# Attention's product with V in two column tiles, the softmax sums in four, and their inverse spread by DMA

**Trace summary.** One profiled execution on the slowest core, in us unless ns is written; L12 is line 12 of the kernel. 1 busy time (PEld: TensorE's weight loads), 2 busy tenths in 40 slices (PEclk: granted clock), 3 DMA queues, 4 the chain that ended last, 5 costly groups with the idle time before them and its releaser, 6 DMA issues.

```text
span 1867.1 us, 31771 instructions; the slowest of 8 cores (1846.9 to 1867.1 us)
## 1 busy us (share of the span) xinstructions
PE 1669.4 (89%) x9292; PEld 767.7 (41%) x9456; DVE 1025.6 (55%) x1891; ACT 1282.9 (69%) x1543; POOL 86.3 (5%) x136
## 2 busy tenths in 40 slices
PE   5999998998989989999999999989888988897665
PEld 2444444433544323344434444543344334432443
DVE  3233336835693657473584653864577446834455
ACT  1455676788778867766565547888777887797343
POOL 2000000011000000000000010000100010000001
PEclk9999999999999999999999999999999999998778
DMA  9621145573423381223122223322433242322444
GB/s 157 148 52 30 45 89 127 124 167 109 127 86 91 97 174 32 77 73 93 44 67 70 69 80 119 91 81 84 137 90 90 85 126 84 91 80 68 133 127 147
DMA packets 92786, 180.35 MB, mean 97 GB/s; under 512 B 9680, under 2 KB 17872, under 8 KB 92624
## 3 DMA queue, kind: packets, MB, share of 16 engines
q1 hardware_dynamic: 66960, 121.67, 21.9%
q0 software_dynamic: 25664, 56.63, 14.5%
HBM read 169.88 MB, written 31.46 MB: 108 GB/s over the span
## 4 chain that ended last, share of the span: by engine, by line
PE 65%; DVE 11%; ACT 9%; issue 8%; DMA 6%; POOL 0%; DVEq 0%; ACTq 0%; SPq 0%; POOLq 0%
PE psg L547 35%; PE pspva L547 10%; PE pspvb L547 9%; PE psa L547 6%; PE psb L547 5%; ACT pb L673 4%; DMA outT<-y 3%; DMA xtb<-xT 2%; DVE sb L860 1%; ACT sg L703 1%; ACT sg L701 1%; DVE sa L842 1%; DMA wsc<-wr 1%; DVE sf L892 1%; DVE xka L870 1%
## 5 line engine op out<-in xcount | busy, mean ns | idle before, releaser
L673 ACT ACTIVATE pb<-psa 128x1024 bf16<-128x1024 f32 x512 | 522.4, 1020 | 395.8 <-PE psa L547 389.2
L673 ACT ACTIVATE pb<-psb 128x1024 bf16<-128x1024 f32 x512 | 521.2, 1018 | 0.0
L547 PE MATMUL psg<-xtb,wr 128*128 128x512 bf16 (+1 forms) x1447 | 350.0, 377 | 34.1 <-DMA xtb<-xT 15.9
L547 PE MATMUL pspva<-pb,vtb 128*128 128x512 bf16 x940 | 294.8, 388 | 25.6 <-DVE ta L795 12.3
L547 PE MATMUL pspvb<-pb,vtb 128*128 128x512 bf16 x999 | 304.5, 385 | 1.2 <-issue 0.2
L547 PEld LDWEIGHTS psg<-xtb,wr 128*128 128x128 bf16 x1472 | 144.9, 100 | 201.8 <-issue 49.3
L547 PE MATMUL psa<-qtb,ktb 64*128 64x512 bf16 x1024 | 201.2, 389 | 26.8 <-ACT pb L673 25.2
L547 PE MATMUL psb<-qtb,ktb 64*128 64x512 bf16 x1024 | 198.0, 381 | 21.6 <-ACT pb L673 19.1
L547 PE MATMUL psg<-xra,wr 128*128 128x512 bf16 (+1 forms) x688 | 156.4, 364 | 18.2 <-ACT sg L701 12.7
L547 PEld LDWEIGHTS pspvb<-pb,vtb 128*128 128x128 bf16 x1024 | 100.2, 99 | 127.0 <-issue 11.6
L547 PE MATMUL psg<-aba,wr 128*128 128x256 bf16 (+1 forms) x892 | 130.9, 296 | 14.7 <-DMA wr<-wsc 4.9
(11 more groups left out here) (54 smaller groups left out, 1490.8 us busy)
## 6 DMA issues: line engine op xcount, KB each, us to landing
wr<-wsc SPq DMA_DIRECT2D x408, 256.0 KB, 2.7
y<-xT POOLq DMA_DIRECT2D x32, 512.0 KB, 5.3
wr<-wts POOLq DMA_DIRECT2D x56, 256.0 KB, 4.8
wsc<-wr SPq DMA_DIRECT2D x56, 256.0 KB, 3.4
outT<-y POOLq DMA_DIRECT2D x28, 512.0 KB, 5.3
xtb<-xT POOLq DMA_DIRECT2D x8, 1024.0 KB, 28.9
outT<-y POOLq DMA_DIRECT2D x8, 256.0 KB, 3.2
musb<-mus SPq DMA_DIRECT2D x1, 9.0 KB, 1.6
```

The costliest lines, as they stand in the source:

```text
L547: return pe.matmul(out, lhsT, rhs, start=start, stop=stop, tile_position=tp, skip_group_check=True)
L673: act.activation(PB[:, pb + 1024 * e:pb + 1024 * (e + 1)], SQ[e][:, :], AF.Exp, scale=SCALE).then_inc(exp_done, 1)
```

**Old kernel.**

| what | value |
|---|---|
| time, median of 3 runs | 1869.57 us (1863.26 to 1872.52) |
| the profiled execution's own time | 1868.7 us |
| its span, slowest core | 1867.1 us |
| TensorE busy | 1669.4 us (89%) |
| ScalarE busy | 1282.9 us (69%) |
| VectorE busy | 1025.6 us (55%) |
| chain that ended last | PE 65%, DVE 11%, ACT 9%, issue 8%, DMA 6% |
| TensorE, ScalarE, VectorE busy in 1300 to 1500 us | 181.8, 159.0, 119.4 us of 200 |
| the 1024 exponentials | 1043.6 us of ScalarE |
| TensorE's waits for ScalarE's exponentials (psa, psb) | 25.2 and 19.1 us |
| granted TensorE clock, mean of the core | 0.970 |

**Task.**

```python
# attention of one sequence, 16 heads of 64, 2048 queries and keys
q = einsum('bsm,hmd->bhsd', x, kernel[0]); k = einsum(..., kernel[1]); v = einsum(..., kernel[2])
scores = einsum('bhsd,bhtd->bhst', q, k) * (1 / 65536)
attn = softmax(scores, axis=-1)
out = einsum('bhst,bhtd->bhsd', attn, v)        # then the product with WO
x = layernorm(x + attention)
# feed-forward: r = sigmoid(xr W_r), k = relu(xk W_k)^2, r * (k W_v)
x = layernorm(x + feed_forward)
```

**Change tried.** V is kept without the columns of ones. For each key tile, P does two matmuls with 64 columns of V, one for each head, in column tiles at 0 and 64 of one bank (PV), and then four matmuls with 32 columns of ones in column tiles at 0, 32, 64 and 96 of another bank (DS), each over 256 columns of pb: a head and a half of the queries. ScalarE reads the sums from PSUM as 128x256, and eight DMAs from the SyncE queue carry the inverse from the 32 partitions of a tile to the 64 partitions of its head. VectorE does one copy and one product of 128x512 in place of two of each.

```diff
-VW = 192
+VW = 128
...
-        now["pe"] = max(now["pe"], at["exp", u, b]) + 0.98
+        now["pe"] = max(now["pe"], at["exp", u, b]) + 0.85
...
-            at["pv"] = dve(now["pe"], 1.4)
-            at["rec", u, hp] = act(at["pv"], 1.85)
+            at["pv"] = dve(now["pe"], 0.7)
+            at["rec", u, hp] = act(now["pe"], 1.0) + 3.0
...
-            later.append((("NM", u, hp), need, 1.4))
+            later.append((("NM", u, hp), need, 0.7))
...
-                        for half, pv in ((0, PVA), (1, PVB)):
-                            if j == 0 and heads:
-                                pe.wait_ge(pvb_ev if half else pva_ev, heads)
-                            for e in range(2):
-                                kt = 2 * j + e
-                                c = (kt * NHP + hp) * VW + 64 * half
-                                last = mm(pv[:, :], VTB[:, c:c + 128],
-                                          PB[:, pb + 1024 * e + 512 * half:pb + 1024 * e + 512 * half + 512],
-                                          kt == 0, kt == NKT - 1)
+                        if j == 0 and heads:
+                            pe.wait_ge(pv_ev, heads)
+
+                        for e in range(2):
+                            kt = 2 * j + e
+                            for c in range(2):
+                                v = (kt * NHP + hp) * VW + 64 * c
+                                w = pb + 1024 * e + 512 * c
+                                mm(PV[64 * c:64 * c + 64, :], VTB[:, v:v + 64], PB[:, w:w + 512],
+                                   kt == 0, kt == NKT - 1, tp=(0, 64 * c))
+
+                        if j == 0 and heads:
+                            pe.wait_ge(ds_ev, heads)
+                        for e in range(2):
+                            kt = 2 * j + e
+                            for c in range(4):
+                                w = pb + 1024 * e + 256 * c
+                                last = mm(DS[32 * c:32 * c + 32, 0:256], ONE[:, :], PB[:, w:w + 256],
+                                          kt == 0, kt == NKT - 1, tp=(0, 32 * c))
                         last.then_inc(P_mm, 1)
...
                     elif kind == "N":
-                        i = n[tok] % 2
+                        act.wait_ge(P_mm, n["P", tok[1], tok[2] * JB + JB - 1])
                         if n[tok] > 1:
-                            act.wait_ge(norm_done, n[tok] - 1)
-                        act.wait_ge(pva_ev, n[tok])
-                        act.activation(DN[0:64, :], TA[i][64:128, :], AF.Ln)
-                        act.wait_ge(pvb_ev, n[tok])
-                        act.activation(DN[64:128, :], TB[i][0:64, :], AF.Ln).then_inc(a_step, 1)
-                        step += 1
-                        act.wait_ge(a_step, step)
-                        act.activation(DN[:, :], DN[:, :], AF.Exp, scale=-1.0).then_inc(rec_done, 1)
+                            act.wait_ge(rec_done, n[tok] - 1)
+                        act.activation(LD[:, :], DS[:, 0:256], AF.Ln).then_inc(ds_ev, 1)
+                        if n[tok] > 2:
+                            act.wait_ge(dn_in[n[tok] % 2], 8 * 16 * ((n[tok] - 1) // 2))
+                        act.wait_ge(ds_ev, n[tok])
+                        act.activation(RC[n[tok] % 2][:, :], LD[:, :], AF.Exp, scale=-1.0).then_inc(rec_done, 1)
...
                     elif kind == "NM":
...
-                        dve.wait_ge(rec_done, n["N", u, hp])
+                        g = n["N", u, hp]
+                        dve.wait_ge(dn_in[g % 2], 8 * 16 * ((g + 1) // 2))
+                        dve.wait_ge(pv_ev, g)
...
+                def spread(u, hp):
+
+                    g = n["N", u, hp]
+                    sp.wait_ge(rec_done, g)
+                    if g > 2:
+                        sp.wait_ge(norm_done, g - 2)
+                    for c in range(4):
+                        for r in range(2):
+                            p0, w = 64 * (c // 2) + 32 * r, 256 * (c % 2)
+                            sp.dma_start(DN[g % 2][p0:p0 + 32, w:w + 256],
+                                         RC[g % 2][32 * c:32 * c + 32, :]).then_inc(dn_in[g % 2], 16)
...
                 for tok in order:
+                    if tok[0] == "N":
+                        held.append((tok[1], tok[2]))
+                    elif held and (tok[0] == "S" or tok == ("NM",) + held[0]):
+                        spread(*held.pop(0))
```

More of the change, by code:

```diff
@@ L469, in build_nc @@
         TA = [sbt("ta0", [128, QT], F32), sbt("ta1", [128, QT], F32)]
-        TB = [sbt("tb0", [128, QT], F32), sbt("tb1", [128, QT], F32)]
-        DN = sbt("dn", [128, QT], F32)
+        DN = [sbt("dn0", [128, QT], F32), sbt("dn1", [128, QT], F32)]
+        LD = sbt("ld", [128, 256], F32)
+        RC = [sbt("rc0", [128, 256], F32), sbt("rc1", [128, 256], F32)]
         SF = sbt("sf", [128, QT], F32)
@@ L477, in build_nc @@
         ONES = sbt("ones", [128, 128], BF16)
+        ONE = sbt("one", [128, 32], BF16)
         MUS = sbt("musb", [128, 18], F32)
         SQ = [pst("psa", [128, 1024]), pst("psb", [128, 1024])]
-        PVA = pst("pspva", [128, 512])
-        PVB = pst("pspvb", [128, 512])
+        PV = pst("pspv", [128, 512])
+        DS = pst("psds", [128, 512])
         BANK = [pst("psg0", [128, 512]), pst("psg1", [128, 512])]
@@ L492, in build_nc @@
         wsc_out = [sem(f"wsc_out{i}") for i in range(NR)]
+        dn_in = [sem("dn_in0"), sem("dn_in1")]
         mm_done = {kind: sem(f"{kind}_mm") for kind in GROUPS}
@@ L497, in build_nc @@
         exp_done, R_ev, R_done = sem("exp_done"), sem("R_ev"), sem("R_done")
-        rec_done, rstd_done, a_step = sem("rec_done"), sem("rstd_done"), sem("a_step")
+        ds_ev, rec_done, rstd_done, a_step = sem("ds_ev"), sem("rec_done"), sem("rstd_done"), sem("a_step")
         sq_done, scaled_done = sem("sq_done"), sem("scaled_done")
@@ L504, in build_nc @@
         mean_ev, var_ev = sem("mean_ev"), sem("var_ev")
-        pva_ev, pvb_ev, norm_done = sem("pva_ev"), sem("pvb_ev"), sem("norm_done")
+        pv_ev, norm_done = sem("pv_ev"), sem("norm_done")
         ysq_done, y2sq_done, apply_done = sem("ysq_done"), sem("y2sq_done"), sem("apply_done")
@@ L744, in _ @@
                 own(dve.memset(ONES[:, :], 1.0 / 1024.0))
-                own(dve.memset(bass.AP(VTB, 64, [[NKT * NHP * VW, 128], [VW, NKT * NHP], [1, 64]]), 1.0))
+                own(dve.memset(ONE[:, :], 1.0))
                 settle()
@@ L781, in _ @@
                         src = BANK[place[tok]]
-                        dve.tensor_copy(
-                            bass.AP(VTB, c, [[NKT * NHP * VW, 128], [VW, 2], [128, 2], [1, 64]]),
-                            src[:, 0:256].rearrange("p (a b c) -> p a b c", a=2, b=2)).then_inc(V_ev, 1)
+                        dve.tensor_copy(VTB[:, c:c + 256], src[:, 0:256]).then_inc(V_ev, 1)
                     elif kind == "Q":
@@ L794, in _ @@
                         dve.wait_ge(P_mm, n["P", u, hp * JB + JB - 1])
-                        dve.tensor_copy(TA[i][:, :], PVA[:, :]).then_inc(pva_ev, 1)
-                        dve.tensor_copy(TB[i][:, :], PVB[:, :]).then_inc(pvb_ev, 1)
+                        if n[tok] > 2:
+                            dve.wait_ge(norm_done, n[tok] - 2)
+                        dve.tensor_copy(TA[i][:, :], PV[:, :]).then_inc(pv_ev, 1)
                     elif kind == "NM":
                         _, u, hp = tok
-                        i = n["N", u, hp] % 2
-                        dve.wait_ge(rec_done, n["N", u, hp])
+                        g = n["N", u, hp]
+                        dve.wait_ge(dn_in[g % 2], 8 * 16 * ((g + 1) // 2))
+                        dve.wait_ge(pv_ev, g)
                         if u:
                             dve.wait_ge(mm_done["WO"], n["WO", u - 1, 7, 1 if u - 1 in SPLIT else FULL])
-                        dve.tensor_tensor(ABA[0:64, hp * QT:(hp + 1) * QT], TA[i][0:64, :], DN[0:64, :], ALU.mult)
-                        dve.tensor_tensor(ABA[64:128, hp * QT:(hp + 1) * QT], TB[i][64:128, :], DN[64:128, :],
+                        dve.tensor_tensor(ABA[:, hp * QT:(hp + 1) * QT], TA[g % 2][:, :], DN[g % 2][:, :],
                                           ALU.mult).then_inc(norm_done, 1)
@@ L929, in keep @@
                     stored[key[:2]] = (slot, 16 * from_input[key])
-                stored = {}
+                def spread(u, hp):
[8 more added lines that the diff above has]
+                                         RC[g % 2][32 * c:32 * c + 32, :]).then_inc(dn_in[g % 2], 16)
+                stored, held = {}, []
                 sp.dma_start(MUS[:, :], mus[:, :]).then_inc(mus_in, 16)
                 for tok in order:
+                    if tok[0] == "N":
+                        held.append((tok[1], tok[2]))
+                    elif held and (tok[0] == "S" or tok == ("NM",) + held[0]):
+                        spread(*held.pop(0))
                     if tok[0] == "mm" and tok[2] == 0:
```

**After the run.** Run time went up by 1.4%.

The kernel with the change takes 1896.12 us against 1867.24 us for the kernel before, medians of four runs each: a ratio of 1.0135 with a 95% interval of 1.0095 to 1.0175. It is slower by 1.35%, about 25 us. (One of the four runs of the change, at 2022.72 us with a lower granted clock on four cores, is in the median of 1896.12 us but left out of the ratio, which goes by the other three, 1892.74 to 1897.87 us.)

The account below looks back on a forecast made before the run. TensorE was taken to set the pace (65% of the chain), ScalarE close behind: 1869.6 - 10 (TensorE) - 20 (ScalarE) + 10 (VectorE stalls, delayed weight loads) gives about 1850 us, 1785 to 1920 us in 8 of 10 cases.

Parts of the forecast that it names:

- The spread: Inverse through eight DMAs: about 3 us later than before; 10 us added for VectorE stalls and delayed weight loads.
- Mostly under other work.: Claim that the inverse's delay of about 3 us through eight DMAs lies mostly under other work.
- TensorE's block: P in each block: overlapping column tiles less two added shape changes, 0.88 to 0.86 us, some 10 us over 512 blocks.
- ScalarE's relief: ScalarE per pair of heads: three 0.63 us operations become two of 0.5, 57 us over 64 pairs; 20 us reach the end.
- The strongest way to the other side: P's four small tiles don't overlap fully: 0.17 us more a block, time near 1915 us; slower by over 0.5%: 0.33.
- the 1785 us for tiles without a pause: P's column tiles need no pause between shapes: 0.2 us a block more comes off, time near 1785 us.

**Why the prediction was wrong.**

The change is slower because the inverse of the softmax sums travels through eight small DMAs for each pair of heads, and VectorE, which works in a fixed order, stands waiting for them in front of work that TensorE needs. With those DMAs taken out and all else kept, the kernel took 0.9951 of the time before in place of 1.0135; with the DMAs issued but nobody waiting, 0.9990. Of the 34 us that the spread, the way over these DMAs, costs (1.84% of 1867 us), about 27 us are VectorE's wait.

The prediction was 1850 us (1785 to 1920 us), faster with a chance of one half: gains of 10 us on TensorE and 20 us by ScalarE, less 10 us for the spread. The measured time lies inside the range, but that is luck: the upper end was drawn for another cause. Between the 20 us forecast as a gain and the 25 us measured as a loss lie 45 us; about 24 of them are the spread's (34 in place of 10), about 21 the gains' (9 in place of 30). Point by point:

- **The spread: the step that failed.** It said that the inverse comes about 3 us later than before, mostly under other work, and added 10 us for stalls of VectorE and delayed weight loads. The mechanism was named and its size was wrong: about 34 us. The 3 us is the allowance that the change writes into plan(), the program that works out the order. One issue of such a DMA takes SyncE 0.575 us; the first is issued 0.1 us after the end of the inverse, the last 4.3 us after the first, it lands 1.9 us later, and VectorE's product starts 0.2 us after that: about 6.5 us (medians over the pairs). With four of the eight left out VectorE's wait fell from 145.2 to 67.9 us and the time to 0.9976. The trace of before had a hint: SyncE's issue of a weight load of 256 KB took 0.320 us there, so that eight of them are 2.6 us before anything lands.
- **"Mostly under other work."** That holds only if the order puts other work there, and for every pair of heads, not on average. In the change as it stands 8.3 us pass between the end of the inverse and the product, but that is not the price of the DMAs: without them the order alone leaves 5.6 us. The table has, worked out from the traces without the DMAs (medians of the eight cores), how far the product stands behind the inverse, and what is missing to 6.5 us, summed over the 64 pairs; then what the runs with the DMAs show (VectorE's wait on the slowest core).

| kernel | inverse to product, median and lower quarter | missing to 6.5 us | VectorE's wait measured | time that the DMAs cost |
|---|---|---|---|---|
| before | 3.4, 0.6 us | 197 us | 244 us | 215 us |
| change, order of before | 5.1, 1.5 us | 162 us | 212 us | 148 us |
| change, its own order | 5.6, 3.3 us | 113 us | 145 us | 34 us |

The new order, made with an allowance of 4 us from the last block to the product, hides most of the spread, not all of it. Why its waits cost so much less for each us than those of the other two was not taken apart.

- **The clock, which the prediction left out.** In one stretch of the kernel after, at 856 to 860 us, TensorE stood still for 4.07 us and then worked at the lower of its two clock levels (granted clock 0.50 in 860 to 864 us). Up to the last scores TensorE worked 46 us at this level in the change, 28 us with the DMAs issued and nobody waiting, and 20 us without them; with the order of before it was 109 us with the DMAs and 21 us without (medians of the eight cores, worked out from the clock's records). In that stretch the scores of the second head start 0.40 us after those of the first (860.69 and 861.09 us), where it is 0.22 us at the full clock. So by estimate, taking half of the work at the lower level as lost, about 9 us of what VectorE's wait costs, and 44 of the 148 us that the DMAs cost in the order of before, go to the lower clock.
- **TensorE's block.** It said that two pairs and two sets of tiles need 0.45 and 0.23 us, that two more changes of shape cost 0.09 us each, and that a block goes from 0.88 to 0.86 us, a gain of 10 us. Measured: 0.89 us, by estimate a loss of 7 us over the 512 blocks. The parts were right to within a few hundredths of a us, but the gain that they left was smaller than that error: the column tiles overlap, as the row tiles of the scores do, and save nothing because the pauses eat the gain. The Trainium skill's page "TensorEngine Tiling (Array Packing)", section Key Properties, says that changing the tiling mode drains TensorE; the trace agrees, with about 0.1 us at each change.
- **ScalarE's relief.** It said two operations of about 0.5 us in place of three of 0.63, 57 us in all, and let 20 us reach the end; it called that a third of TensorE's 44 us of waits for the exponentials, but 20 us is a third of the 57, and a third of the 44 is 15. Measured: 0.39 and 0.42 us; ScalarE's busy time fell by 73 us, and TensorE's waits for the exponentials from 44 to 30 us. With the DMAs out the kernel gained 9 us (0.5%) in the new order and 19 us (1.0%) in the order of before, where TensorE's and ScalarE's gains together were forecast as 30 us. How that gain is shared between ScalarE, VectorE and TensorE was not taken apart.
- **The strongest way to the other side.** It was that the four small tiles don't overlap because each has a weight load of its own, 0.2 us a set. The two sets take 0.34 us with a pause in it, so they overlap; this rival was the wrong one. The kernel did land between the forecast and that rival's 1915 us, by another cause. Neither 1915 us nor the 1785 us for tiles without a pause follows from the figures given for them: 0.17 and 0.2 us a block are 87 and 102 us over 512 blocks, where the forecast moves by 65 us each way without a reason given.

One smaller part is not the DMAs': the new order itself. In the kernel after, the last pair's product stands in VectorE's order behind sixteen operations of the layer norm of the unit before. The timeline of VectorE (start, us) shows the first and the last of them, and TensorE's next start:

```profile
1734.72 0.68 DVE L853 TENSOR_TENSOR sa<-y,lnm 128x512 f32<-128x512 f32 x1
1735.51 0.69 DVE L855 TENSOR_TENSOR y<-sa,rst 128x512 f32<-128x512 f32 x1
...
1745.31 0.69 DVE L855 TENSOR_TENSOR y<-sa,rst 128x512 f32<-128x512 f32 x1
1745.91 0.69 DVE L815 TENSOR_TENSOR aba<-ta,dn 128x512 bf16<-128x512 f32 x1
```

```profile
1746.75 5.27 PE L551 MATMUL psg<-aba,wr 128*128 128x256 bf16 x32 [12.83 <-DVE aba L815]
```

The wait of 12.8 us stands there without any DMA too, and is 2.1 us with the order of before. It came from the costs given to plan(). From TensorE's last scores to the end the new order takes 166 us, with the DMAs and without, and the order of before 150 us (without the DMAs); up to the last scores the new order is 6 us shorter without the DMAs (1678 against 1684 us; all medians of the eight cores). This fits the half per cent between the two orders without DMAs; an order with the shorter end alone was not tested.

**What to carry to other kernels.**

A value that moves between partitions by DMA costs the issuing queue's time for each DMA in a row, then a landing, and only then the consumer; read the issue time of a DMA from the trace, multiply it by the number, and compare it with the slack that the order leaves, piece by piece: the pairs with little slack pay, and the mean or the median hides them. A wait on an engine with slack is not free when that engine also empties the banks of the one without: follow what stands behind the wait in its order, and look at the granted clock after it. Where several tiled shapes alternate on TensorE, count the changes of shape before the columns that are saved.

**What the runs showed of the hardware.**

- A DMA of 32 KB from 32 partitions to 32 others takes SyncE longer to issue (0.575 us) than one of 256 KB over 128 partitions (0.320 us). I had thought of the issue as small; the Trainium skill's page "DMA: Bandwidth & Descriptors", section "Anatomy of one DMA — SWDGE (gpsimd) path", which is about the other way of issuing, puts the sequencer's dispatch at about 50 ns and the fixed cost of a DMA at about 2.0 us. The 1.9 us to landing agree with the second; for SyncE's issue here the measured 0.575 us decides.
- Column tiles of 64 and of 32 columns overlap nearly fully: eight matmuls of 256 columns with eight weight loads between them went by in 0.34 us, the pause before the next shape included. One after another, at half the 0.22 us of a matmul with 512 columns each, they would need about 0.9 us by estimate.
- TensorE's granted clock fell from 1.00 to 0.50 while TensorE stood still for 4.07 us, and TensorE's next work, in 860 to 864 us, went at 0.50. Over the cores of a run, the mean granted clock was 0.973 to 0.981 with the order of before and no DMAs, and 0.945 to 0.953 with the DMAs, where TensorE waits more.
